# Bias adds moved from TensorE to GpSimd, more store slots, and own keys loaded block by block, in a two-layer transformer kernel

### Which function is being tuned?

```
x = x + xattn0(layernorm(x), ctx)         # q, k, v with biases; output: merged @ w_o.T + b_o
x = x + ffn0(layernorm(x))                # inside: rmsnorm, rotary causal attention, then rmsnorm, 8 experts, top 2
x = x + xattn1(layernorm(x), ctx)         # causal attention on ctx and own rows; output: merged @ Wout + bout
x = x + ffn1(layernorm(x))                # relu(t @ w1 + b1) @ w2 + b2, then layernorm of (t + that)
```

### What does the change do?

The products with ones of both output projections and of the last feed-forward are gone. The bias rows are loaded, repeated over 128 partitions, and GpSimd adds them to the residual, four tiles in one instruction: ahead of VectorE's sums in the output projections, and to the normalised rows, once they have been turned, in the feed-forward. The slots for the parts on their way out become 8, 6 and 8 in the preparations 0, 1 and 2 (4 in the context stage still). The first group's own keys are loaded in 4 blocks of 512 columns, 6 transfers each, after jobs 8 to 11, and each block's first scores wait for its own block's landing.

```diff
 class Project:
-                self.parts = take(4, 3, QB, dt=BF16)
+                self.kept = kept
+                self.parts = take(kept, 3, QB, dt=BF16)
...
-                eng.wait_ge(self.parts_stored[n % 4], 16 * (n // 4 + 1))
+                eng.wait_ge(self.parts_stored[n % self.kept], 16 * (n // self.kept + 1))
...
 class Prepare:     # kept=8, 6, 8 for i = 0, 1, 2
                 def load_first(n):
-                    if attention.has_own and n == queries:
-                        for m in range(NB):
-                            project.wait_stored(eng, m)
-                        attention.load_keys(eng, 0, 0, True, attention.k_landed[0])
                     b = n - queries - 2
+                    if attention.has_own and -2 <= b < NB - 2:
+                        project.wait_stored(eng, b + 2)
+                        attention.load_first_keys(eng, b + 2)
                     if 0 <= b < NB:
                         project.wait_stored(eng, queries + b)
                         attention.load_queries(eng, b, 0)
...
             def pool(self, eng):
+                if self.output is not None:
+                    self.output.add_bias(eng)
+                    eng.wait_ge(self.output.bias_added, NT // SPB)
                 self.attention.set_ones(eng, 0)
...
 class Attention:
                         if b == 0:
-                            eng.wait_ge(self.k_landed[group % 2], 16 * self.k_loads * (group // 2 + 1))
+                            eng.wait_ge(self.k_landed[group % 2], self.keys_after(group))
+                        if n < NB and self.has_own:
+                            eng.wait_ge(self.first_landed[b], 16 * 6)
...
+            def load_first_keys(self, eng, b):
+                c0 = b * QB
+                for slot, part in enumerate(K_PARTS):
+                    eng.dma_start(self.k[0][slot * DK:(slot + 1) * DK, :, self.own0 + c0:self.own0 + c0 + QB],
+                                  k_parts_own[self.i][part, 0:G * DK, c0:c0 + QB].rearrange("(j d) c -> d j c", d=DK)
+                                  ).then_inc(self.first_landed[b], 16)
...
 class Output:
+            def add_bias(self, eng):
+                if self.bias is None:
+                    return
+                eng.wait_ge(self.bias_landed, 16)
+                for c in range(NT // SPB):
+                    part = self.residual[:, c * SPB:(c + 1) * SPB, :]
+                    eng.tensor_tensor(part, part, self.bias_rows.unsqueeze(1).to_broadcast([P, SPB, D]),
+                                      ALU.add).then_inc(self.bias_added, 1)
...
-                                              start=(k == 0), stop=(k == KH - 1 and self.bias is None))
-                        if self.bias is not None:
-                            last = eng.matmul(dst, ones[0:1, :], self.bias, start=False, stop=True)
+                                              start=(k == 0), stop=(k == KH - 1))
...
                 for n in range(NT // 2):
+                    if self.bias is not None and n % 2 == 0:
+                        eng.wait_ge(self.bias_added, n // 2 + 1)
...
 class FeedForward:
             def pool(self, eng):
+                self.output.add_bias(eng)
                 self.norm.pool(eng)
+                eng.wait_ge(self.b2_landed, 16)
+                for c in range(NT // SPB):
+                    eng.wait_ge(self.turn.turned, KH * (c + 1))
+                    part = XN[:, c * SPB:(c + 1) * SPB, :]
+                    eng.tensor_tensor(part, part, self.b2_rows.unsqueeze(1).to_broadcast([P, SPB, D]),
+                                      ALU.add).then_inc(self.b2_added, 1)
...
-                            last = eng.matmul(dst, ones[0:1, :], rows[:, ROW["b2"], :], start=False, stop=True)
...
             def dve(self, eng):
                 self.output.dve(eng, self.norm)
+                eng.wait_ge(self.b2_added, NT // SPB)
```

More of the change, by code:

```diff
@@ L198, in build, with __init__ @@
             SLOTS = 4
-            def __init__(self, take, src, jobs, value_jobs, cos=None, sin=None):
+            def __init__(self, take, src, jobs, value_jobs, cos=None, sin=None, kept=4):
                 self.src, self.jobs, self.value_jobs, self.cos, self.sin = src, jobs, value_jobs, cos, sin
                 self.rest = take(4, QB)
-                self.parts = take(4, 3, QB, dt=BF16)
+                self.kept = kept
+                self.parts = take(kept, 3, QB, dt=BF16)
                 self.values = take(self.SLOTS * H, VW).rearrange("p (s h) w -> p s h w", s=self.SLOTS)
@@ L215, in __init__ @@
                 self.low_ready = sem("project_low_ready")
-                self.parts_stored = [sem(f"project_parts_stored{i}") for i in range(4)]
+                self.parts_stored = [sem(f"project_parts_stored{i}") for i in range(kept)]
                 self.value_projected = sem("project_value_projected")
@@ L267, in act @@
                         j = self.jobs[n]
-                        high, w = self.parts[:, n % 4, 0, 0:j["n"]], j["n"]
-                        if n >= 4:
-                            eng.wait_ge(self.parts_stored[n % 4], 16 * (n // 4))
+                        high, w = self.parts[:, n % self.kept, 0, 0:j["n"]], j["n"]
+                        if n >= self.kept:
+                            eng.wait_ge(self.parts_stored[n % self.kept], 16 * (n // self.kept))
                         if self.cos is not None:
@@ L284, in act @@
                         eng.wait_ge(self.rest_ready, m + 1)
-                        eng.activation(self.parts[:, m % 4, 1, 0:w], self.rest[:, m % 4, 0:w],
+                        eng.activation(self.parts[:, m % self.kept, 1, 0:w], self.rest[:, m % 4, 0:w],
                                        ACT.Copy).then_inc(self.middle_ready, 1)
@@ L307, in dve @@
                         w = j["n"]
-                        rest, high = self.rest[:, m % 4, 0:w], self.parts[:, m % 4, 0, 0:w]
+                        rest, high = self.rest[:, m % 4, 0:w], self.parts[:, m % self.kept, 0, 0:w]
                         eng.wait_ge(self.high_ready, m + 1)
@@ L348, in pool @@
                         eng.wait_ge(self.middle_ready, m + 1)
-                        eng.tensor_tensor(self.parts[:, m % 4, 2, 0:w], self.rest[:, m % 4, 0:w],
-                                          self.parts[:, m % 4, 1, 0:w], ALU.subtract).then_inc(self.low_ready, 1)
+                        eng.tensor_tensor(self.parts[:, m % self.kept, 2, 0:w], self.rest[:, m % 4, 0:w],
+                                          self.parts[:, m % self.kept, 1, 0:w], ALU.subtract).then_inc(self.low_ready, 1)
             def sp(self, eng, after=None):
@@ L364, in sp @@
                     eng.dma_start(dst.rearrange("a p c -> p a c"),
-                                  self.parts[:, n % 4, :, 0:j["n"]]).then_inc(self.parts_stored[n % 4], 16)
+                                  self.parts[:, n % self.kept, :, 0:j["n"]]).then_inc(self.parts_stored[n % self.kept], 16)
                     if after is not None:
                         after(n)
-                for i in range(4):
-                    eng.wait_ge(self.parts_stored[i], 16 * len(range(i, len(self.jobs), 4)))
+                for i in range(self.kept):
+                    eng.wait_ge(self.parts_stored[i], 16 * len(range(i, len(self.jobs), self.kept)))
                 for i in range(self.SLOTS):
@@ L551, in __init__ @@
                     jobs, values_of = feature_jobs(weights["q0"], q_parts[0], S, cols[:, COL["q0"], :]), []
-                    self.project = Project(take, turned, jobs, values_of)
+                    self.project = Project(take, turned, jobs, values_of, kept=8)
                 elif i == 1:
@@ L558, in __init__ @@
                     self.project = Project(take, turned, jobs, value_jobs(weights["v1"], v_own[1], S),
-                                           cos=self.tables[:, 0], sin=self.tables[:, 1])
+                                           cos=self.tables[:, 0], sin=self.tables[:, 1], kept=6)
                 else:
@@ L563, in __init__ @@
                     self.project = Project(take, turned, jobs,
-                                           value_jobs(weights["kv2"][:, :, D:2 * D], v_own[2], S))
+                                           value_jobs(weights["kv2"][:, :, D:2 * D], v_own[2], S), kept=8)
                 self.handed = attention.handed
@@ L662, in __init__ @@
                 self.handed = sem(f"{name}_handed")
+                self.first_landed = [sem(f"{name}_first_landed{i}") for i in range(NB)]
                 self.k_landed = [sem(f"{name}_k_landed{i}") for i in range(2)]
@@ L1110, in v_loads, with keys_after @@
                 return 2 * self.has_ctx + self.has_own
+            def keys_after(self, group):
+                loads = 16 * self.k_loads * (group // 2 + 1)
+                return loads if group % 2 else loads - 16 * 6 * self.has_own
             def load_keys(self, eng, par, group, own, landed):
@@ L1171, in sp @@
```

(21 more changed lines are left out.)

### What does the profiler show before the change?

How to read it: one execution, slowest core, us unless ns; L and a number is a source line. 1 busy time by engine, 2 the same in 40 slices (tenths; PEclk the granted TensorE clock), 3 DMA queues, 4 the chain that set the end, 5 groups by cost and what they waited for, 6 DMA issues and landing times. The chain is left out here.

```text
span 3111.0 us, 56326 instructions
## 1 busy us (share of the span) xinstructions
PE 2840.1 (91%) x21966; PEld 1330.8 (43%) x21967; DVE 2013.9 (65%) x3855; ACT 1666.7 (54%) x3631; POOL 338.7 (11%) x508
## 2 busy tenths in 40 slices
PE   7899999998979999946999747999999999999997
PEld 4344444444534444334666532333343343333454
DVE  3598998982478878341222247888888888885123
ACT  2267777775236676811222121666776777778621
POOL 1200000001520111122000151100000000000000
PEclk9799999999979999967999876999999999999999
DMA  6700110001440320071000159000400310000100
GB/s 227 170 9 22 34 33 19 13 3 48 128 106 7 56 50 12 5 245 55 30 30 30 44 153 167 6 6 6 66 11 6 50 28 6 7 1 1 35 7 20
DMA packets 136009, 152.04 MB, mean 49 GB/s; under 512 B 16144, under 2 KB 115033, under 8 KB 135516
## 3 DMA queue, kind: packets, MB, share of 16 engines
q1 hardware_dynamic: 132700, 140.39, 18.3%
q0 software_dynamic: 3072, 8.39, 0.8%
HBM read 95.91 MB, written 52.24 MB: 48 GB/s over the span
## 5 line engine op out<-in xcount | busy, mean ns | idle before, releaser
L1000 DVE TENSOR_REDUCE arena<-PS 128x1 f32<-128x512 f32 (+5 forms) x2976 | 1660.8, 631 | 234.9 <-PE PS L877 182.3
L973 ACT ACTIVATE arena<-PS 128x512 f32<-128x512 f32 (+4 forms) x2944 | 1400.3, 626 | 515.4 <-PE PS L877 372.7
L877 PE MATMUL PS<-arena 99*128 99x512 bf16 (+10 forms) x4912 | 994.6, 342 | 52.1 <-DVE arena L319 14.1
L877 PEld LDWEIGHTS PS<-arena 96*128 96x128 bf16 (+1 forms) x4912 | 415.1, 99 | 683.3 <-DVE arena L1000 196.3
L938 PE MATMUL PS<-arena 128*32 128x512 f32 (+4 forms) x5888 | 662.3, 569 | 1.5 <-POOL arena L1089 0.8
L880 PE MATMUL PS<-arena 96*32 96x400 bf16 (+3 forms) x7360 | 434.4, 366 | 6.2 <-DVE arena L316 3.6
L880 PEld LDWEIGHTS PS<-arena 96*32 96x32 bf16 (+2 forms) x7360 | 193.6, 96 | 278.3 <-ACT arena L973 89.7
L938 PEld LDWEIGHTS PS<-arena 128*32 128x32 f32 (+1 forms) x5888 | 161.5, 109 | 288.4 <-issue 186.6
L1485 ACT ACTIVATE arena<-PS 128x352 f32<-128x352 f32 x78 | 36.2, 464 | 331.1 <-PE PS L1428 331.1
L1428 PE MATMUL PS<-arena 128*128 x624 | 204.3, 471 | 2.5 <-DVE arena L1615 2.5
L1089 POOL TENSOR_SCALAR_AFFINE_SELECT arena<-arena 128x512 f32<-128x512 f32 x128 | 81.0, 635 | 872.5 <-ACT arena L973 871.0
(11 more groups left out here) (145 smaller groups left out, 1572.7 us busy)
## 6 DMA issues: line engine op xcount, KB each, us to landing
arena<-q_parts SPq DMA_DIRECT2D x288, 64.0 KB, 2.4
arena<-k_parts_own SPq DMA_DIRECT2D x48, 256.0 KB, 9.4
arena<-k_parts_ctx SPq DMA_DIRECT2D x48, 200.1 KB, 8.9
q_parts<-arena SPq DMA_DIRECT2D x24, 384.0 KB, 5.0
v_own<-arena SPq DMA_DIRECT2D x32, 256.0 KB, 3.5
arena<-v_own SPq DMA_DIRECT2D x8, 1024.0 KB
v_ctx<-arena SPq DMA_DIRECT2D x24, 256.0 KB, 3.1
arena<-v_ctx SPq DMA_DIRECT2D x8, 768.0 KB
```

The lines of the kernel that those rows point to most:

```text
L877: return eng.matmul(dst, lhs, rhs, start=start, stop=stop)
L973: eng.activation(self.probs[count % self.DEEP][0:r, j, q0:QB], PS[0:r, bank, q0:QB], ACT.Exp, scale=SCALE).then_inc(self.probs_ready, 1)
L1000: eng.tensor_reduce(self.peaks[n % 2][:, G * s + j:G * s + j + heads, c], PS[:, bank, 0:self.width(self.pieces[n % NB][k])].rearrange("p ( ...
```

### How long did it take before?

| | before |
|---|---|
| median of 3 runs | 3117.3 us |
| the profiled execution | 3112.74 us |
| its span | 3111.0 us |
| TensorE (PE) busy | 2840.1 us, 91% |
| VectorE (DVE) busy | 2013.9 us, 65% |
| ScalarE (ACT) busy | 1666.7 us, 54% |
| GpSimd (POOL) busy | 338.7 us, 11% |
| DMA, mean over the span | 49 GB/s |

### Did it help?

Change in run time: -1.3%.

The changed kernel took 3074.45 us, the median of 4 runs (3072.66 to 3079.25), beside 3117.57 us for the kernel before (3112.41 to 3121.79). The ratio is 0.9865, with a 95% interval of 0.9846 to 0.9884: 43 us or 1.3% less, clear of the interval.

A forecast was written before the change was run, and what follows sets the result against it. The prediction took the kernel, where changed, as mostly bound by TensorE or a wait holding it up. Savings of 7 + 9.5 + 10 + 9 + 3 + 3 = 41.5 us from 3117.3, slightly reduced, gave 3078 us, range 3062 to 3096.

The forecast's parts named there:

- the 26.5 us counted for them: Bias products removed from TensorE: 7 us in the two-norm output stage, 9.5 in the last one, 10 in the feed-forward.
- their 15 us: Slots and key blocks in the three preparations: 9 us saved in the third, 3 us in each of the first two.
- 7, 9.5 and 10 us for the three parts: Savings claimed for the output stage with two norms, the last output stage and the feed-forward, without bias products.
- the queue of ScalarE's squares: Squares queued on ScalarE behind the output stage with two norms, a reason to count only 7 us there.
- GpSimd's adds hide: GpSimd's bias adds, about 2.3 us per 128x1024 and 9 us for four, hide beside transposes and weights.
- the worst case of 3130 us: GpSimd's adds slow VectorE and 24 key loads delay stores and queries, costing some 40 us; slower was given 0.02.
- the slots' gain would be kept: With eight slots the third preparation's projections run on, 9 us of 14 saved; 3 us in each of the first two.
- 3, 3 and 9 us for the three preparations: Savings from removed waits for stores of q_parts in the first, second and third preparation.
- The warning about the 24 key loads: Third preparation: SyncE issues 24 key loads instead of 6, near 0.5 us each, holding back the first queries.

### Why the forecast time came out right, and which of its steps did not

**The direction and the total were right.** 3078 us was forecast with a range of 3062 to 3096; 3074.45 us was measured, against 3117.57 before. That the total came within 4 us is partly luck: the biases brought more than the 26.5 us counted for them (34 to 41 us) and the slots and key blocks less than their 15 us (2 to 7 us), and the two errors cancel.

**The main cause is the move of the bias adds to GpSimd.** With that move alone, slots and key loads as before, the kernel took 3076.77 us, 41 of the 43 us. The three parts of the program that held bias products shrank from 50.9 to 39.4 us, from 45.1 to 33.8 us and from 141.7 to 130.3 us.

**The biases were mis-sized, at 26.5 us in place of 34.** The forecast priced a bias product by its own time in the chain, 0.62 us, and took 7, 9.5 and 10 us for the three parts. But 16 tiles of the last output projection went from 26.96 to 14.08 us, 0.81 us for each product taken out, at the same granted clock of 1.00; in the feed-forward a pass with 8 of them went from 62.8 to 56.2 us, 0.82 us each. The real products around a bias product were slow too: four took 1.06 us, and take 0.88 us without it. In the output projections 1.3 to 2.3 us of the 12.9 did not reach the next product, because VectorE, not TensorE, set the pace at the end; the queue of ScalarE's squares that the forecast counted against the first of them cost less than it said.

**That GpSimd's adds hide was right,** and with it fell the worst case of 3130 us. Four adds took 9.3 us where 9 were forecast, and ran beside transposes and products. They did touch VectorE: its first 128x1024 subtraction in the last stage took 3.33 us, 1.22 us before, and a 128x4 operation in the earlier output stage 1.84 in place of 0.17 us. The Trainium skill's page "SBUF — State Buffer" (Who interferes with whom) says that a VectorE instruction with two SBUF inputs contends with a GpSimd instruction that reads SBUF, and that VectorE's two-port modes do as well; the trace agrees. It was not free: the chain of waits of the last stage runs through the stretched subtraction, and transposes behind a second one (3.39 us beside the feed-forward's adds) waited 0.90 us for it. At most the 1.3 to 2.3 us above can be its price in an output projection; no run tells it from VectorE's own work.

**The step that failed is that the slots' gain would be kept.** The forecast counted 3, 3 and 9 us for the three preparations. At their ends it was nearly so: 2.2, 2.5 and 7.4 us. But attention 1 grew from 453.4 to 458.4 us and attention 2 from 1033.4 to 1039.4 us. Preparation and attention together are 2.5 us worse for the second and 1.4 us better for the third, in executions that vary by as much. Slots and key blocks alone, with the biases back on TensorE, gave 3110.41 us, 7 us in place of 15, and in its trace the same two attentions grew by 5.7 and 6.8 us; on top of the biases they gave 2.3 us, too little to tell from nothing.

**Where it went.** The first scores need the peaks (the maxima of the scores by row), which go out in a 12 KB store behind the loads of the second group of heads. TensorE's wait for it grew from 9.97 to 13.45 us in attention 1, and in attention 2 from nothing to 4.48 us: 8 of the 11 us by which the two attentions grew. Starting the attention sooner does not let these loads land sooner, since SyncE issues them only when every part has been stored: in attention 1 they came 10.9 us after TensorE's first product, 7.1 us before the change, so nearer to the peak store, and the first score followed that store by 16.8 us, 13.4 before. SyncE's issue of the store lasted 12.18 us of the 16.8, 9.19 us before. In attention 2 SyncE itself was late, held for 22 us by one load of the second group: it issued the first peak store 49.0 us after the first product, 45.6 before, though VectorE had the peaks ready at 45.6 us. With the second group's loads put behind the first two peak stores, the changed kernel took 3054.34 us, 20 us less, the first score of attention 1 came 3.2 us after its store, and the issue took 0.76 us. That is more than the change had given back, as most of the wait in attention 1 was there before it. The page "DMA: Bandwidth & Descriptors" of the Trainium skill (Queues, rings and completion order) says that a semaphore's increment lands only after every earlier write of that DMA engine; by that rule a small store waits for what its engines still have to write, and the trace agrees in kind. It does not tell this from plain sharing of busy engines, and most of the delay passed before the store's issue was done.

**The warning about the 24 key loads was right in kind.** In the third preparation TensorE's projections were done, and it waited 6.4 us for queries that SyncE issued behind three blocks of keys. With the keys in one load again it waited 10.1 us for them, since the big load ran ahead of the queries, but SyncE was free sooner, and the kernel took 3072.55 us, 1.9 us less than with blocks and within the noise. So the blocks moved the wait without removing it.

**What stays open.** In the trace of the kernel with the biases moved alone, the three parts that held bias products explain 34.6 of the 41 us; 2.3 us lie ahead of the first preparation, where nothing differs, and the rest is spread and of the size of the spread between runs (3112 to 3122 us for one program). TensorE's granted clock was also lower around the wait in attention 1 (0.50 over 27.3 us; with the second group's loads put later, 0.50 over 6.8 us and then 1.00 over 20.6 us); what that costs apart from the wait was not measured.

### What carries over to other kernels?

Price a small product inside a run of large ones by the pitch of the whole run with and without it, not by its own row: here a bias row cost TensorE 0.81 us, and its row said 0.62. When a wait for a slot or a buffer is removed, follow the path on to the next thing it must meet, here a tiny store behind bulk loads in one queue; a gain ahead of such a gate is not a gain. Issue bulk prefetches behind the small transfers that the next result hangs on, if there is time for both: in this kernel the loads of the next group, needed much later, held up 12 KB and cost 20 us.

### What did the runs show of the hardware that was not expected?

- A product of one row of ones with a 1x256 float32 row, laid between products of 128 rows, cost 0.81 us per tile at full granted clock, while a whole tile of four 128x256 instructions took 0.88 us. Its first weight load began only with its product (2932.83 and 2932.84 us), while those between the 128-row products ran 0.2 us ahead. Its weight loads took 181 to 184 ns in the trace of the kernel before, as against 186 to 190 ns for 128 rows. The page "TensorE: Matmul & The Clock Gate" of the Trainium skill (LDWEIGHTS) says that a weight load's time goes by its columns and not by its rows; the trace agrees.
- A store of 12 KB took 16.8 us from issue to the score that needed it, with 3.5 MB of loads issued in the 6 us ahead of it, and 3.2 us with 1 MB. SyncE's issue of it lasted 12.18 and 0.76 us.
- One issue of a load of values on SyncE's queue lasted 22.13 us, while most others took 0.4 to 0.5 us, so a queue's program can run late by its issues alone.
- GpSimd's adds stretched VectorE's 128x1024 subtraction from 1.22 to 3.33 us and a 128x4 operation from 0.17 to 1.84 us; the latter began during one of GpSimd's adds and ended within 0.03 us of it.
